# Products of zeros at the opening of TensorE's order: seven in front of the first transposes taken out, three put behind them

## The chip, the cores and the metric

The kernel runs on one core of one Trainium2 chip. The metric is the device time of one execution in microseconds; the time of a kernel is the median of its runs.

## The reference

One decoder layer on x of shape (4, 256, 256): attention with rotary positions and 16 heads, cross attention to a context, and a feed-forward part with eight experts (two chosen per token) and a shared one. Each part has a layer norm in front and a residual around it.

```python
x = x + _L0_attn_ref(_layernorm(x, axis=-1), L0_attn_Wqkv, L0_attn_Wo)
x = x + _L0_xattn_ref(_layernorm(x, axis=-1), ctx_2048, mask_BxS2_bk0)
x = x + _L0_ffn_ref(_layernorm(x, axis=-1), L0_ffn_gate_w, L0_ffn_w1, ..., L0_ffn_sw3)
```

The attention part begins with `qkv = x @ Wqkv` on the normalised rows, which the opening of the kernel works toward:

```python
m = jnp.mean(x, axis=axis, keepdims=True)
v = jnp.var(x, axis=axis, keepdims=True)
return (x - m) / jnp.sqrt(v + eps)
```

## The kernel before

Each engine runs one list of steps, written out by hand in `ORDER` and walked by `steps(engine)`. Engines meet through semaphores only: a step waits for counts that steps of other engines raise. Nothing reorders the steps, so a step whose input is ready still waits behind what stands ahead of it on its engine.

Work is tiled by batch entry `b` (0 to 3, 256 tokens, two tiles of 128 rows). For one entry the attention opens with this sequence:

- `ln1.b`: DVE takes mean and variance of the rows (L591, L594), POOL makes the reciprocal deviation and the shift (L369 to L372)
- `ln1n.b`: ACT writes the normalised rows `xn1` (L447)
- `xt.b`: TensorE transposes `xn1` with four products against `ident` into a bank (L790); it waits for `ln_xn0`, raised by `ln1n.b`. On ACT, `xt.b` is the copy of that bank to `xt_s` (L435)
- `qk.n`: TensorE multiplies `xt_s` by the query and key columns of `wqkv_s` (L796), one step for each of the two token tiles; it waits for that copy and, the first time, for the load of the weights (`w_in`)
- DVE applies the rotation (`rope_c` L646, `rope_s` L649), POOL adds (`rot` L391), ACT and POOL write the stack `stk` (L500, L501, L398, L401), and TensorE transposes the stack (`tr`, L947) for the scores.

TensorE also multiplies zeros. `still` is a tile of zeros that POOL writes first (L356), and `idle_products(bank, n)` issues `n` products `still` x `still` of 128x512 in bfloat16 (L904) whose result nobody reads. Sixteen of them stand ahead of the whole list (L908); in the list, `early.n` is `n` more of them into `ps_tail`, and `late.n` into `ps_qk`. The first transposes write `ps_x1` (bank 0), the products of zeros write `ps_tail` (bank 2).

Later stages are the scores and softmax of four batch entries (`m`, `mt`, `s`, `pv`), the output product, cross attention (`t2`, `xs`, `pt`, `ro`), and the feed-forward part (`up`, L783, and `dn`, L894), which TensorE fills from about 120 us to the end. `mt.n` puts the row maxima into `q_t` by a DMA from `negm_t`. Loads from memory are issued by SP, in its own order; those of the opening wait for no engine.

Of the kernel before, what the change touches and what calls it, by code (L numbers as in the profile page):

```python
# [87 lines left out]
        dn.23 up.24 dn.24 up.25 up.26 dn.25 up.27 dn.26 dn.27 y.1  # L88
    """,
    "PE": """  # L90
        early.4 early.3 xt.0 qk.0 qk.1 early.1 v.0 xt.1 tr.0 tr.1 qk.2 tr.2 tr.3 m.0 tr.4 tr.5 m.1 m.2 tr.6 m.3 tr.7
        qk.3 m.4 m.5 v.1 m.6 m.7 xt.2 m.8 m.9 mt.0 m.10 m.11 early.2 mt.1 early.1 tr.8 tr.9 s.0 s.1 early.1 tr.10
        tr.11 tr.12 qk.4 tr.13 s.2 s.3 tr.14 tr.15 s.4 s.5 m.12 m.13 s.6 m.14 m.15 s.7 m.16 m.17 pv.0 m.18 s.8 m.19
        s.9 m.20 s.10 m.21 pv.1 m.22 m.23 s.11 qk.5 mt.2 tr.16 tr.17 pv.2 tr.18 s.12 s.13 pv.3 s.14 tr.19 s.15 v.2
# [984 lines left out]
```

## Time and profile before

| | us |
|---|---|
| time, median of 3 runs | 271.42 (271.0 to 271.74) |
| span of the profiled execution | 269.6 |
| TensorE products, busy | 256.9 (95% of the span) |
| ACT, busy | 171.5 (64%) |
| DVE, busy | 163.0 (60%) |
| POOL, busy | 121.3 (45%) |

The page gives no other time for the profiled execution than its span, from the first to the last instruction. The median of the runs is 1.8 us above it, which is what lies around the span or differs between executions. Matmuls are pipelined: each record is longer than the distance to the next one, so the cost of one in a row of equals is read from the distance between starts, and not from its record.

### The profile page before, as it was taken

The numbers are of one execution on the slowest core, as the hardware profiler recorded it, in microseconds if no ns is written. First come the engines' busy times: TensorE is split into PE (matmuls) and PEld (weight loads), VectorE is DVE, ScalarE is ACT, GpSimd is POOL, SyncE is SP. The second block draws the span as 40 slices with busy tenths as digits, with TensorE's granted clock in tenths as the row PEclk, the third lists the DMA queues.
The fourth block names the chain that finished last, engine by engine and source line by source line (L and its number), as shares of the span: only waits on it lengthen the run. The fifth ranks groups of instructions, "written<-read, shape, count | busy, mean of one in ns | idle before, by whom it ended". The sixth has DMA issues, their size and how long they took to land.

```text
span 269.6 us, 4787 instructions
## 1 busy us (share of the span) xinstructions
PE 256.9 (95%) x1770; PEld 204.6 (76%) x1770; DVE 163.0 (60%) x337; ACT 171.5 (64%) x288; POOL 121.3 (45%) x131
## 2 busy tenths in 40 slices
PE   7888989989999999999999999989999999999994
PEld 2457756857877778767788888878888887989884
DVE  3379985965768666775482665654644663654653
ACT  8369588988995999999998383177333452232220
POOL 4274573996869739698569156433030000000000
PEclk9999999999999999999999999999999999999999
DMA  7892000000002006100207700000000009800002
GB/s 212 332 409 84 1 2 0 4 6 0 2 0 78 5 0 227 50 5 0 80 2 214 216 0 4 0 0 4 0 0 0 2 29 249 233 0 0 2 1 78
DMA packets 11575, 17.07 MB, mean 63 GB/s; under 512 B 1617, under 2 KB 7953, under 8 KB 11553
## 3 DMA queue, kind: packets, MB, share of 16 engines
q1 hardware_dynamic: 11552, 16.77, 19.3%
q8 instruction: 14, 0.23, 0.3%
q14 instruction: 9, 0.07, 0.1%
HBM read 15.62 MB, written 1.08 MB: 62 GB/s over the span
## 4 chain that ended last, share of the span: by engine, by line
PE 74%; ACT 8%; issue 6%; DVE 5%; DMA 4%; POOL 2%; DVEq 0%; ACTq 0%; POOLq 0%
PE bank L783 25%; PE bank L894 12%; PE bank L796 11%; PE bank L837 4%; PE bank L947 4%; PE bank L790 3%; PE bank L904 3%; PE bank L861 3%; PE bank L823 2%; PE bank L816 2%; PE bank L841 2%; DMA q_t<-negm_t 2%; DMA comb_b<-comb_dram 2%; ACT prob L525 1%; ACT q_t L511 1%
## 5 line engine op out<-in xcount | busy, mean ns | idle before, releaser
L409 POOL TENSOR_TENSOR prob_lo<-prob,prob_hi 128x1536 f16<-128x1536 f32 x16 | 50.3, 3150 | 8.6 <-ACT prob_hi L532 8.6
L783 PE MATMUL bank<-x_hi,w_hi 128*128 128x512 f32 x112 | 45.6, 407 | 0.5 <-DVE h_c L751 0.4
L783 PE MATMUL bank<-x_hi,w_lo 128*128 128x512 f32 x112 | 44.2, 395 | 0.0
L783 PE MATMUL bank<-x_lo,w_hi 128*128 128x512 f32 x112 | 44.1, 393 | 0.0
L765 DVE TENSOR_TENSOR h_lo<-h_c,h_hi 128x512 fp32r<-128x512 f32 x28 | 20.3, 732 | 27.2 <-ACT h_hi L575 27.1
L609 DVE TENSOR_REDUCE negm<-bank 128x2 f32<-128x512 f32 (+1 forms) x48 | 31.5, 685 | 5.0 <-PE bank L818 3.0
L894 PE MATMUL bank<-w_hi,h_hi 128*128 128x256 f32 x112 | 32.7, 292 | 0.4 <-DVE h_lo L765 0.4
L569 ACT ACTIVATE h_s<-bank 128x512 f32<-128x512 f32 x28 | 16.5, 595 | 25.0 <-PE bank L783 24.9
L894 PE MATMUL bank<-w_lo,h_hi 128*128 128x256 f32 x112 | 31.7, 283 | 0.0
L894 PE MATMUL bank<-w_hi,h_lo 128*128 128x256 f32 x112 | 31.7, 283 | 0.0
L575 ACT CAST h_hi<-h_c 128x512 fp32r<-128x512 f32 x28 | 17.2, 618 | 22.4 <-PE bank L894 14.0
L525 ACT ACTIVATE prob<-bank 128x512 f32<-128x512 f32 x48 | 27.2, 595 | 3.1 <-PE bank L841 2.8
L751 DVE TENSOR_TENSOR h_c<-bank,h_s 128x512 f32<-128x512 f32 x28 | 19.3, 688 | 14.3 <-ACT h_s L569 11.4
L783 PEld LDWEIGHTS bank<-x_hi,w_hi 128*128 128x128 f32 x112 | 21.1, 189 | 5.6 <-DVE h_c L751 0.8
L783 PEld LDWEIGHTS bank<-x_hi,w_lo 128*128 128x128 f32 x112 | 21.0, 188 | 5.0
L783 PEld LDWEIGHTS bank<-x_lo,w_hi 128*128 128x128 f32 x112 | 21.1, 188 | 4.0
L532 ACT CAST prob_hi<-prob 128x1536 f16<-128x1536 f32 x16 | 23.6, 1475 | 0.3
L837 PE MATMUL bank<-q_t,k_t 113*128 113x512 f32 (+1 forms) x64 | 22.7, 411 | 0.9 <-DMA q_t<-negm_t 0.6
L796 PE MATMUL bank<-wqkv_s,xt_s 128*128 128x512 f32 (+1 forms) x64 | 22.6, 488 | 0.7 <-ACT xt_s L435 0.7
L894 PEld LDWEIGHTS bank<-w_hi,h_hi 128*128 128x128 f32 x112 | 21.4, 191 | 1.6 <-DVE h_lo L765 1.1
L894 PEld LDWEIGHTS bank<-w_lo,h_hi 128*128 128x128 f32 x112 | 21.4, 191 | 0.5
L894 PEld LDWEIGHTS bank<-w_hi,h_lo 128*128 128x128 f32 x112 | 21.4, 191 | 0.0
(123 smaller groups left out, 540.3 us busy)
## 6 DMA issues: line engine op xcount, KB each, us to landing
w_raw<-w SPq DMA_DIRECT2D x3, 1792.0 KB, 8.9
comb_b<-comb_dram SPq DMA_DIRECT2D x8, 256.0 KB, 5.2
res<-x SPq DMA_DIRECT2D x4, 256.0 KB, 7.4
ctxt_s<-ctx_t SPq DMA_DIRECT2D x4, 256.0 KB, 5.5
ctx_s<-ctx SPq DMA_DIRECT2D x4, 256.0 KB, 5.6
out<-res SPq DMA_DIRECT2D x8, 128.0 KB, 3.1
comb_b<-comb_dram SPq DMA_DIRECT2D x4, 224.0 KB, 4.6
wqkv_s<-wqkv SPq DMA_DIRECT2D x1, 768.0 KB, 5.4
```

Source lines behind the costliest of these rows:

```text
L409: eng.tensor_tensor(prob_lo[:, b % 2], prob[:, b % 2], prob_hi[:, b % 2], ALU.subtract)\
L525: act.activation(prob[:, g % 2, i, :], ps_s[b % 2][:], ACT.Exp, scale=DH ** -0.5)\
L532: act.copy(prob_hi[:, b % 2], prob[:, b % 2]).then_inc(s["p_hi"], 1)
L569: act.activation(h_s[:, m % 2], h1_bank[h_pair(m)][:], ACT.Silu).then_inc(s["hs_ok"], 1)
L575: act.copy(h_hi[:, m % 2], h_c[:, m % 2]).then_inc(s["hhi_ok"], 1)
L609: dve.tensor_reduce(maxes, bk[:].rearrange("p (r k) -> p r k", r=maxes.shape[-1]), AX.X, ALU.max, negate=True).then_inc(s["sm_max"], 1)
L751: ins = dve.tensor_tensor(h_c[:, m % 2], h2_bank[h_pair(m)][:], h_s[:, m % 2], ALU.mult)
L765: dve.tensor_tensor(h_lo[:, m % 2], h_c[:, m % 2], h_hi[:, m % 2].bitcast(F32), ALU.subtract)\
L783: ins = pe.matmul(dst, a(k), c(k), start=(k == 0 and i == 0), stop=(k == kt - 1 and i == 2))
L796: ins = pe.matmul(dst, lhs(k), rhs(k), start=(k == 0), stop=(k == KC - 1))
L837: pe.matmul(ps_s[n % 2][:, c * w:(c + 1) * w], k_t[0:SHIFT + 1, b % 2, j, k0:k0 + P], q_t[0:SHIFT + 1, b % 2, j, :, k0:S], start=(c == 0), ...
L894: ins = pe.matmul(y_tile(t), a[:, m % 2, tok], c[:, j, :], start=(j == 0 and i == 0 and t % 2 == 0), stop=(j == FT - 1 and i == 2), skip_g ...
```

## The change

Only TensorE's list is changed. Two steps of products of zeros, `early.4` and `early.3`, stood ahead of `xt.0`. The first is gone, and `early.3` stands between `xt.0` and `qk.0`. The sixteen products ahead of the list stay. In all there are four products fewer.

```diff
     "PE": """
-        early.4 early.3 xt.0 qk.0 qk.1 early.1 v.0 xt.1 tr.0 tr.1 qk.2 tr.2 tr.3 m.0 tr.4 tr.5 m.1 m.2 tr.6 m.3 tr.7
+        xt.0 early.3 qk.0 qk.1 early.1 v.0 xt.1 tr.0 tr.1 qk.2 tr.2 tr.3 m.0 tr.4 tr.5 m.1 m.2 tr.6 m.3 tr.7
```

On TensorE at the start of its program, `still` is the tile of zeros, `ident` and `xn` are the operands of the first transposes, and `wqkv_s` and `xt_s` those of `qk.0` and `qk.1`:

```order
 L777 UNCONDITIONAL_BRANCH
-L904 MATMUL bank<-still 128x512 x23
+L904 MATMUL bank<-still 128x512 x16
 L790 MATMUL bank<-ident,xn 128x128 x4
+L904 MATMUL bank<-still 128x512 x3
 L796 MATMUL bank<-wqkv_s,xt_s 128x512 x4
 L904 MATMUL bank<-still 128x512
```

The transposes move from behind 23 products of zeros to behind 16, and three products now stand between them and the first real products. No instruction of another engine moves.

## Rows read from the trace of the kernel before

**Rows 1.** Page, parts 1, 2 and 4: busy time, granted clock, chain by engine.
```profile
PE 256.9 (95%) x1770; PEld 204.6 (76%) x1770; DVE 163.0 (60%) x337; ACT 171.5 (64%) x288; POOL 121.3 (45%) x131
...
PEclk9999999999999999999999999999999999999999
...
PE 74%; ACT 8%; issue 6%; DVE 5%; DMA 4%; POOL 2%; DVEq 0%; ACTq 0%; POOLq 0%
```

**Rows 2.** Chain that ended last, its opening and one later piece: start us, us, what.
```profile
9.20 0.45 PE bank L790 x4
9.67 0.59 ACT xt_s L435
...
12.40 0.69 DVE rope_c L646
...
13.84 1.28 POOL rot L391
...
36.26 0.64 PE bank L947 x4
```

**Rows 3.** Timeline, PE: start us, us, line, operation, xcount [idle before <-releaser].
```profile
1.36 7.83 PE L904 MATMUL bank<-still 128*128 128x512 bf16 x23 [1.36 <-POOL still L356]
9.03 0.60 PE L790 MATMUL bank<-ident,xn 128*128 128x128 f32 x4
10.31 3.70 PE L796 MATMUL bank<-wqkv_s,xt_s 128*128 128x512 f32 x8 [0.68 <-ACT xt_s L435]
13.85 0.38 PE L904 MATMUL bank<-still 128*128 128x512 bf16 x1
14.06 1.89 PE L796 MATMUL bank<-wqkv_s,xt_s 128*128 128x256 f32 x8
15.79 0.60 PE L790 MATMUL bank<-ident,xn 128*128 128x128 f32 x4
17.31 1.09 PE L947 MATMUL bank<-ident,stk 128*128 128x128 f32 x8 [0.92 <-POOL stk L401]
```

**Rows 4.** Timeline, PEld (weight loads of TensorE), same columns.
```profile
1.77 0.15 PEld L904 LDWEIGHTS bank<-still 128*128 128x128 bf16 x1 [0.28 <-issue]
...
6.46 0.15 PEld L904 LDWEIGHTS bank<-still 128*128 128x128 bf16 x1 [0.28 <-issue]
6.88 1.83 PEld L904 LDWEIGHTS bank<-still 128*128 128x128 bf16 x9 [0.26 <-issue]
```

**Rows 5.** Timeline, all engines: the weights' issue, ACT and POOL around the transposes.
```profile
1.29 0.45 SPq L301 DMA_DIRECT2D wqkv_s<-wqkv  x1
...
6.11 0.24 POOL L372 TENSOR_SCALAR shift<-shift 128x2 f32<-128x2 f32 x1
...
6.38 1.09 ACT L447 ACTIVATE xn<-res,shift,rstd 128x256 f32<-128x256 f32 x2 [0.49 <-POOL shift L372]
...
10.11 0.23 POOL L372 TENSOR_SCALAR shift<-shift 128x2 f32<-128x2 f32 x1
...
10.37 1.09 ACT L447 ACTIVATE xn<-res,shift,rstd 128x256 f32<-128x256 f32 x2
...
15.14 0.62 ACT L500 CAST stk<-rot 128x512 fp32r<-128x512 f32 x1 [3.67 <-POOL rot L391]
```

**Rows 6.** Page, part 6: issues xcount, KB each, us to landing.
```profile
wqkv_s<-wqkv SPq DMA_DIRECT2D x1, 768.0 KB, 5.4
```

**Rows 7.** Answer on the tile w_raw, 0 to 30 us.
```profile
L469 ACT CAST w_hi<-w_raw x2: 617/618/620, 22.1 to 22.6; 128x512 fp32r<-128x512 f32 x2
L305 SPq DMA_DIRECT2D w_raw<-w x1: 469/469/469, 3.3 to 3.3; - x1
...
DMA to landing us min/median/max: 8.9/10.4/11.9
```

**Rows 8.** Chain that ended last, later: the two longest transfers of the row shift.
```profile
57.87 3.28 DMA q_t<-negm_t
...
113.91 1.94 DMA q_t<-negm_t
```

## The prediction

> **What bounds the kernel now.** I read the page first. TensorE's products are busy for 95% of the span, and 74% of the chain that ended last is TensorE's [rows 1]. So what shortens TensorE's own path shortens the kernel, as long as nobody else has an appointment that does not move with it. The granted clock stands at 9 in every slice, which is 90% or more of full speed [rows 1]; what rate the array itself ran at in the opening is read from the distances between its instructions, below.
>
> Then the opening of the chain of waits. It goes through the products of zeros until the transposes of `xt.0`, which the chain places at 9.20 us, then through ACT's copy `xt_s` at 9.67, the products of `qk.0`, DVE's rotation at 12.40 and POOL's `rot` at 13.84 [rows 2]. The reader is to see that the first useful thing TensorE does is at 9.03 us [rows 3], and that what held it there was no other engine: no idle time stands before the row, it follows the products of zeros directly.
>
> Third, when its input was ready. ACT wrote the normalised rows from 6.38 us for 1.09 us, so they were ready at 7.47 [rows 5]. The transposes began at 9.03 [rows 3]. They stood 1.56 us behind products that compute nothing.
>
> **The products that are taken out.** The weight loads show their pace, one load for each product. From 1.77 to 6.46 us they come every 0.43 us (these are the first and the last of twelve single loads: 4.69 us over 11 distances), and the last nine, merged in the row of 6.88, take 1.83 us in all [rows 4]. With the last of these loads lasting about 0.15 us at most, that is 1.68 to 1.73 us over 8 distances, 0.21 to 0.215 us each. Two more loads stand at 1.36 us, so there are 23. So the array ran at its lower level (1.2 GHz) for the first thirteen products and at the upper one (2.4 GHz) from the fourteenth on: 512 columns in 0.427 us are 1.2 columns per ns, in 0.213 us 2.4. The starts agree: 1.36 + 13 x 0.427 = 6.91 us, and 10 x 0.213 more make 9.04, where the transposes stand at 9.03 [rows 3]. The seven that go were issued after the rise, so they cost 7 x 0.213 = 1.49 us and not 7 x 0.427 = 2.99 us. The first 16 are untouched, and with them the time from 1.36 us to the rise.
>
> The transposes can then issue at 9.03 - 1.49 = 7.54 us. The rows are ready at 7.47, plus some 0.05 us until the waiting engine goes on: the copy starts at 9.67 behind transposes that ended at 9.63 [rows 2, 3], and ACT starts at 6.38 behind a POOL row that ends at 6.35 [rows 5]. That is 7.52 us, which is no later than 7.54. It is close: an eighth product taken out would have brought nothing. If TensorE has to wait a moment, the group itself may last a little longer: four transposes behind idle time took 0.64 us in the chain (piece of 36.26 us [rows 2]), those of `xt.0` with no idle time 0.60 in all [rows 3]. So the gain is between 1.43 us (both) and 1.49 us, and I take 1.45 us, since the two instants lie only 0.02 us apart.
>
> **The products that are put in.** Three stand behind the transposes, where TensorE before sat idle 0.68 us for ACT's copy [rows 3]. A product of zeros takes 0.213 us at the upper level, three take 0.64 us. The transposes give their place on the array free before their record ends: a product that follows them issues some 0.44 us after the first of them (the chain counts 0.45 us for the four [rows 2]). So from the start T of the transposes, the three are issued from T + 0.44 and make room at T + 1.08. In the profile before, the products of `qk.0` began at 10.31, which is 9.03 + 1.28 [rows 3]. They need T + 1.28 in any case, because of the copy of 0.59 us [rows 2]. The cover is 0.20 us long, so these three cost nothing. They would cost something if they ran at the lower level: 3 x 0.427 = 1.28 us would end at T + 1.72, 0.44 us too late. They write bank 2, and the copy reads bank 0, so ACT does not wait for them.
>
> The bounds of that term are therefore 0 and 0.44 us lost; I take 0, as the nearest row (the product at 13.85 us, with the next one issued 0.21 us later at 14.06 [rows 3]) is at the upper level.
>
> **What comes next, and whether it moves too.** `qk.0` would begin at 10.31 - 1.45 = 8.86 us. What it and its followers need from elsewhere doesn't move, so each is compared.
> - The load of `wqkv_s` lands 5.4 us after its issue [rows 6]; SP issues it at 1.3 us [rows 5]. That makes 6.7 us, 2.1 us before it is needed.
> - POOL works on the second normalisation until 10.34 and ACT until 11.46 [rows 5]. POOL's `rot` moves from 13.84 [rows 2] to 12.39 and ACT's first write of the stack from 15.14 [rows 5] to 13.7, both still 2 us behind. The second transposes stood at 15.79 [rows 3] and would come at 14.3, 2.9 us behind ACT's rows.
> - ACT reads `w_raw` first at 22.1 us [rows 7], now 20.6. The load was issued at 3.3 us, and neither of the two loads took over 11.9 us: it lies there by 15.2 [rows 7].
> - The row shifts are DMAs that ACT's `negm_t` releases, so they move with the rest.
>
> Nothing that stays where it was comes last there. From 10.3 us on I expect the same picture 1.45 us further left, up to the end. The sum: 269.6 - 1.45 = 268.15 us of span, and the same 1.8 us around it, 271.42 - 1.45 = 269.97, so **270.0 us**, or 0.53% less. About 0.3% (0.81 us) is what a measurement of this kernel can tell from no change.
>
> **A rule on the clock.** In the one execution profiled, thirteen products were slow [rows 4]. The Trainium skill, "TensorE: Matmul & The Clock Gate", in Part 1, says that the moment at which the clock rises varies between runs of the same kernel, and that one kernel counted 6, 11 or 14 slow products. By its 6 the seven products would have come so early that the wait for ACT hid nearly all of them, an estimate from that page alone. No row here shows a second execution. The mechanism is the first rival.
>
> **Rival 1: in most executions the rise is earlier, and part of the gain is hidden.** Each slow product fewer brings everything behind it 0.213 us forward, before and after. But the changed kernel is already bound by ACT's rows at 7.52, so only the kernel before would profit. With four slow products fewer, its transposes start at 9.03 - 0.85 = 8.18, and the change gains 0.66 us; with seven fewer they start at 7.54, and it gains nothing. For it: the spread of the three times, 0.74 us, could hold such differences. Against it: the profile has no idle time before 9.03. A late first load of x works the same way. Price: 0.2 to 1.1 us gained, 270.3 to 271.2, middle 270.8 us.
>
> **Rival 2: the shift is eaten later.** Two transfers of the row shift stand in the chain with 3.28 and 1.94 us [rows 8], the same kind of DMA, 1.34 us apart. If what makes the long one long is tied to an instant and not to the kernel's progress, a start 1.45 us earlier waits 1.3 us more. Then 271.3 us, the same as before. Against it: both follow ACT's copy of the maxima, and no row here ties them to an instant. The opposite draw would give 1.34 us on top, 268.6 us.
>
> **Rival 3, slower: the array falls back to its lower level.** Place: the stretch from the end of the 16 products to `qk.1`. TensorE has now multiplied 16 times without a pause instead of 23 when it comes to the transposes. If the level is taken back there and stays down as long as at the start, from 1.36 us to about 6.9 [rows 3, 4], 5.5 us run at half the rate, and 2.75 us are lost, less the gain of 1.45: 271.42 + 1.30 = 272.7 us. It decides the sign as soon as the low stretch on TensorE's path lasts over 2.9 us. For it: fewer products ahead. Against it, in rows: before the change TensorE was idle 0.68 us behind `xt.0` and 0.92 us before the row of 17.31, and neither lowered the level: from the product at 13.85 to the next it is still 0.21 us, and the eight transposes at 17.31 took 1.09 us where four took 0.60, so 0.12 for each one more [rows 3]. After the change the idle time at the first place is shorter, some 0.2 us.
>
> **That the change doesn't do what it says** would need the wait for ACT's rows to end at 9.0; the row of 6.38 speaks against that. It is the far end of rival 1.
>
> **How the numbers follow.** My forecast, 269.97 us with 269.5 to 270.5 around it, has a chance of 0.57. Rival 1 has 0.18, at 270.8 us; a third of it lies under 270.6. Rival 2 has 0.13 at 271.3 us, and its opposite draw 0.03 at 268.6. Rival 3 has 0.09, at 272.7 us. Faster by over 0.3% means under 270.6 us: 0.57 + 0.06 + 0.03 = 0.66. Within 0.3%: 0.12 + 0.13 = 0.25, less 0.01 for a part of rival 2 that overshoots, 0.24. Slower: 0.09 + 0.01 = 0.10. The range from 269.3 to 271.5 us takes in the forecast, rival 1 and most of rival 2, and leaves out rival 3, the opposite draw and some tail of rival 2, under 0.2 in all.
>
> **What would show it.** In the profile after, the products of zeros in one run should be 16, ending near 7.7 us; the transposes should start at 7.5 to 7.6; the copy near 8.2; `qk.0` at 8.8 to 8.9 with three products of zeros inside the gap; POOL's `rot` at 12.4 us; the span should be 268.1 us. If the weight loads behind 7 us stand 0.43 us apart, it is rival 3. If all that holds and the span is not shorter, it is rival 2, and a place where the distance between both traces shrinks must be found. If the transposes start at 7.5 but the times hardly differ, other executions rise earlier, and it is rival 1. The prediction is wrong if any load or engine of the opening that I set aside comes last at 8.9 us.

## The result and the profile after

The changed kernel takes 268.79 us (median of 6 runs, 268.65 to 269.09). The kernel before, run beside it, takes 270.91 us (6 runs, 269.75 to 271.74). The ratio is 0.9929, with a 95% interval from 0.9905 to 0.9953. So the change gains 2.1 us against the kernel before beside it, where 1.45 us were forecast, and the time lies under the range. Of the 1.18 us between the forecast of 269.97 and the 268.79, 0.51 come from the starting value, 271.42 in the profiled kernel's three runs against 270.91 here, and 0.67 from the gain.

The page after, with the lines that answer to [rows 1]:

```profile
span 267.3 us, 4780 instructions
...
PE 256.1 (96%) x1766; PEld 204.0 (76%) x1766; DVE 163.0 (61%) x337; ACT 171.5 (64%) x288; POOL 121.2 (45%) x131
...
PE 76%; ACT 8%; issue 6%; DVE 5%; DMA 3%; POOL 2%; DVEq 0%; ACTq 0%; POOLq 0%
```

The span is 2.3 us shorter. TensorE's busy time is 0.8 us shorter, which is the four products. In the chain, DMA went from 4% to 3%.

The timeline of TensorE in the opening (start us, us, line, operation, count), which answers to [rows 3]:

```profile
1.36 6.42 PE L904 MATMUL bank<-still 128*128 128x512 bf16 x16 [1.36 <-POOL still L356]
7.70 0.63 PE L790 MATMUL bank<-ident,xn 128*128 128x128 f32 x4
8.17 0.81 PE L904 MATMUL bank<-still 128*128 128x512 bf16 x3
9.01 3.70 PE L796 MATMUL bank<-wqkv_s,xt_s 128*128 128x512 f32 x8
12.54 0.38 PE L904 MATMUL bank<-still 128*128 128x512 bf16 x1
```

The transposes come at 7.70 instead of 9.03 us and the first real products at 9.01 instead of 10.31, so the opening gained 1.30 us. The products behind the transposes lie in the gap, as forecast. Two more views of the same stretch, the weight loads ([rows 4]) and then ACT and POOL ([rows 5]):

```profile
6.89 0.15 PEld L904 LDWEIGHTS bank<-still 128*128 128x128 bf16 x1 [0.28 <-issue]
7.19 0.10 PEld L904 LDWEIGHTS bank<-still 128*128 128x128 bf16 x1 [0.15 <-issue]
7.67 0.42 PEld L790 LDWEIGHTS bank<-ident,xn 128*128 128x128 f32 x4 [0.38 <-issue]
```

```profile
6.47 1.09 ACT L447 ACTIVATE xn<-res,shift,rstd 128x256 f32<-128x256 f32 x2 [0.57 <-POOL shift L372]
...
8.37 0.59 ACT L435 COPY xt_s<-bank 128x512 f32<-128x512 f32 x1 [0.81 <-PE bank L790]
...
12.54 1.27 POOL L391 TENSOR_TENSOR rot<-rope_c,rope_s 128x512 f32<-128x512 f32 x1 [3.13 <-DVE rope_s L649]
...
13.84 0.62 ACT L500 CAST stk<-rot 128x512 fp32r<-128x512 f32 x1 [3.31 <-POOL rot L391]
```

POOL's `rot` and ACT's first write of the stack both come 1.30 us earlier ([rows 2, 5]: 13.84 and 15.14). From there TensorE and ACT do everything 1.30 us earlier until 56.6 us, where SP issues the row shift of step `mt.2`, at 56.56 instead of 57.87. Then the two traces part. TensorE's first product behind the shift, after:

```profile
56.56 0.56 SPq L311 DMA_DIRECT2D q_t<-negm_t  x1
...
59.00 0.48 PE L837 MATMUL bank<-q_t,k_t 113*128 113x512 f32 x1
```

and before:

```profile
61.20 0.50 PE L837 MATMUL bank<-q_t,k_t 113*128 113x512 f32 x1 [0.64 <-DMA q_t<-negm_t]
```

This product comes 2.20 us earlier and no longer waits. The chain of waits after shows no transfer there at all; where [rows 8] has 3.28 us of DMA, it goes through ACT's copies and TensorE:

```profile
55.85 0.22 PE bank L973 x2
56.07 0.57 issue
56.63 0.65 PE bank L947 x4
57.28 0.02 issue
...
57.36 0.40 ACT q_t L510
...
57.95 0.59 ACT q_t L511
...
58.59 0.66 PE bank L947 x4
59.24 0.24 PE bank L837
```

So of the 2.3 us of span, 1.30 come from the opening, 0.90 from this one place 48 us later, and 0.1 from differences behind it. The question for the experiments is where the 0.90 us come from.

What moves packets around the shift is seen in the DMA view of the stretch from 56.5 to 60.6 us, in 40 slices of 0.1 us each. First the kernel before, then the one after:

```profile
GB/s 0 0 0 0 0 0 0 0 0 0 0 0 0 0 0 0 0 0 0 0 0 0 0 80 160 70 60 20 0 0 0 0 0 10 0 0 0 0 0 0
```

```profile
GB/s 0 0 0 0 0 0 0 0 0 0 80 0 50 80 20 10 0 160 0 0 0 0 0 0 0 0 0 0 0 0 0 0 0 0 0 0 0 0 0 0
```

A row of the shift is 1 KB and shows as 10, so its sixteen rows are the 70, 60, 20 and the lone 10 before, and the 50, 80, 20 and 10 after. The first 80 of each view is a packet of 8 KB of another queue, `q14 instruction`. The slice with 160 is a single packet of the queue that the page calls `q8 instruction`, 16 KB long. Before, it started at 58.99 us, 0.09 us ahead of the first row of the shift, and took 0.99 us; fifteen rows moved meanwhile, and one (the lone 10) only at 59.97, when the packet was over. After, it started at 58.31, when the shift's rows were through. It moved by 0.68 us, not by 1.30.

### The profile page after: what moved, and what is told of

It reads as the page before. It is cut to its first block, busy times and chain, and to the rows that moved or that the text cites. A ratio compares the mean times of both kernels' runs of the same rounds, so it can differ in the third digit from the quotient of the medians.

```text
span 267.3 us, 4780 instructions
## 1 busy us (share of the span) xinstructions
PE 256.1 (96%) x1766; PEld 204.0 (76%) x1766; DVE 163.0 (61%) x337; ACT 171.5 (64%) x288; POOL 121.2 (45%) x131
## 4 chain that ended last, share of the span: by engine, by line
PE 76%; ACT 8%; issue 6%; DVE 5%; DMA 3%; POOL 2%; DVEq 0%; ACTq 0%; POOLq 0%
PE bank L783 25%; PE bank L894 12%; PE bank L796 11%; PE bank L947 4%; PE bank L837 4%; PE bank L790 3%; PE bank L861 3%; PE bank L904 3%; PE bank L823 2%; PE bank L816 2%; PE bank L841 2%; ACT q_t L511 2%; DMA comb_b<-comb_dram 1%; ACT q_t L510 1%; PE bank L818 1%
## 5 line engine op out<-in xcount | busy, mean ns | idle before, releaser
L765 DVE TENSOR_TENSOR h_lo<-h_c,h_hi 128x512 fp32r<-128x512 f32 x28 | 20.9, 751 | 27.2 <-ACT h_hi L575 27.2
```

The costliest lines, as they stand in the source:

```text
L765: dve.tensor_tensor(h_lo[:, m % 2], h_c[:, m % 2], h_hi[:, m % 2].bitcast(F32), ALU.subtract)\
```

## Experiments

Each run stands beside runs of the kernel before, whose median was 270.67 to 270.91 us from one group of runs to the next; so a difference between two changed kernels of different groups is good to some 0.2 us.

Two theories were on record. **F**: a 16 KB load of TensorE's own instructions fell on the shift's packets before the change and held one back. Its place depends on how many instructions stand ahead of it in TensorE's program, and the change took out eight (four products, each with its weight load), so that it now comes after the shift. **G**: the further 0.9 us is a consequence of the earlier opening.

### The four products put back at another place

```diff
-        xt.0 early.3 qk.0 qk.1 early.1 v.0 xt.1 tr.0 tr.1
+        xt.0 early.3 qk.0 qk.1 early.1 v.0 xt.1 early.4 tr.0 tr.1
```

> The changed kernel with the four products of zeros that it lacks put back in TensorE's idle time of 0.92 us ahead of tr.0, where they should cost nothing. The opening then keeps its gain of 1.30 us, but TensorE's program again has as many instructions ahead of the row shift of 57 us as the kernel before. Theory F (the further 0.9 us came from TensorE's instruction load, whose place depends on how many instructions stand ahead of it, no longer falling on the row shift's transfer): the chain shows the shift with some 3.3 us again, the span is 268.3, and the time is 0.4 to 1.0 us above the changed kernel. Theory G (the further 0.9 us is a consequence of the earlier opening alone): the same time as the changed kernel, 268.8.

Measured: 270.04 us (8 runs, 269.69 to 270.31), 1.25 us above the changed kernel; ratio to the kernel before 0.9973, 0.9958 to 0.9988. The copy of the opening stands at 8.38 us, so the opening is kept. The shift is back in the chain:

```profile
56.58 3.62 DMA q_t<-negm_t
```

### The kernel before with four others taken out

```diff
-        m.10 m.11 early.2 mt.1 early.1 tr.8 tr.9 s.0 s.1 early.1 tr.10
+        m.10 m.11 mt.1 tr.8 tr.9 s.0 s.1 tr.10
```

> The kernel before with its opening untouched; the four products of zeros of early.2, early.1, early.1 at 34 to 38 us, which stand in idle time, are taken out instead. TensorE has then as few instructions ahead of the row shift of 57 us as the changed kernel. Theory F: the shift takes some 2.2 us instead of 3.28 and the time is 0.5 to 0.9 us under the kernel before, with an opening that is not a hair earlier. Theory G: no gain, within 0.2 us of the kernel before. If the products at 34 us did keep TensorE's level up, the time is over 1 us longer.

Measured: 270.00 us (8 runs, 269.52 to 270.08) beside 270.67; ratio 0.9967, 0.9954 to 0.9980. The shift left the chain here too. But the profile of this run shows two things more. The weight loads of the opening:

```profile
4.33 0.15 PEld L904 LDWEIGHTS bank<-still 128*128 128x128 bf16 x1 [0.28 <-issue]
4.67 2.90 PEld L904 LDWEIGHTS bank<-still 128*128 128x128 bf16 x14 [0.20 <-issue]
7.70 0.57 PEld L790 LDWEIGHTS bank<-ident,xn 128*128 128x128 f32 x4
```

In this execution the level rose at 4.7 us and not at 6.9, and the transposes of a kernel with all 23 products began at 7.9, not 9.03. That is rival 1 of the prediction, seen. And the sums of busy time by stretch show the granted clock (the column behind the engines):

```profile
35.30:38.70 3.40, 3.40 (x15) 2.79 (x15) 1.76 (x1) 2.75 (x6) 2.22 (x2) 0.50 0.01 2
38.80:60.00 21.20, 19.92 (x181) 14.55 (x179) 15.24 (x29) 17.73 (x28) 14.27 (x7) 1.00 0.01 3
```

From 35.3 to 38.7 us TensorE ran at its lower level (1.2 GHz), having had the idle places that the four products used to fill. Five of the eight runs have a mean clock of 0.991 or 0.992 and take 269.99 to 270.08 us; the three at 1.0 take 269.52 to 269.81. So those products earn about 0.3 us where the level falls, and not the over 1 us that was expected for that case. The gain of 0.7 us agrees with F, but with two other effects in it this run doesn't prove it.

### One part of the change alone

Four products out, three still in front:

```diff
-        early.4 early.3 xt.0 qk.0
+        early.3 xt.0 qk.0
```

> One part of the change alone: four products out in front of the transposes, the other three still in front. The opening gains 4 x 0.213 = 0.85 us. Theory F: as the instructions are as few as in the changed kernel, another 0.5 to 0.9 us come on top, 1.4 to 1.7 us under the kernel before. Theory G: the gain goes with the opening's, 0.85 of 1.30 parts of 2.1, so 1.4 us if it is in proportion and 0.85 us if it comes only from 1.30 on. The pair with e4 decides.

Measured: 268.97 us (5 runs, 268.62 to 269.05), ratio 0.9928, 0.9914 to 0.9942.

No product out, three moved behind:

```diff
-        early.4 early.3 xt.0 qk.0
+        early.4 xt.0 early.3 qk.0
```

> The other part alone: no product is taken out, three stand behind the transposes instead of in front. The opening gains 3 x 0.213 = 0.64 us. Theory F: as many instructions as before the change, so nothing on top, 0.64 us under the kernel before and the shift still at some 3.3 us. Theory G: in proportion, 1.0 us.

Measured: 270.07 us (12 runs, 269.66 to 272.94), ratio 0.9986, 0.9963 to 1.0008. By the medians, the two parts gain 1.7 and 0.6 us; but the interval of the second reaches beyond 1, so its gain is not clear of noise. The first has most of the gain, though it moves the transposes by only one product more than the second.

The profiled execution of the second part is its slowest, 272.94 us, and shows what can follow a held-up shift. The busy sums by stretch:

```profile
56.00:61.90 5.90, 3.74 (x43) 2.52 (x41) 2.72 (x7) 4.23 (x7) 4.92 (x3) 1.00 0.03 7
61.90:65.20 3.30, 3.30 (x34) 2.64 (x33) 1.37 (x3) 2.54 (x5) 1.23 (x2) 0.50 0.00 0
65.30:70.00 4.70, 4.70 (x30) 3.99 (x29) 2.25 (x5) 3.67 (x6) 3.04 (x2) 1.00 0.00 0
```

The shift took 3.96 us, TensorE was idle for over 2 of the 5.9 us ahead of 61.9, and then ran at 1.2 GHz until 65.2. The level fell behind that idle time; that the idle time took it down was not tried. It is what rival 3 had in mind, at a place where the prediction had not looked for it.

### The number of instructions alone

Eight instructions more and not one column more:

```diff
-            idle_products(ps_tail, 16)
+            for _ in range(8):
+                pe.matmul(ps_tail[:, 0:256], still[:, 0:P], still[:, 0:256], start=True, stop=True)
+            idle_products(ps_tail, 12)
```

> The changed kernel in which four of the sixteen products ahead of the list are cut into two of 256 columns each. The columns, TensorE's time and everything it does behind them stay the same; its program has eight more instructions ahead of the row shift of 57 us (four products, each with its weight load), as many as before the change. Theory F (place of the instruction load): the load of TensorE's instructions falls on the shift again, the shift takes over 3 us, and the time is that of the first experiment, 269.7 to 270.3. Theory G (the earlier opening alone): 268.8.

Measured: 269.91 us (12 runs, 269.46 to 270.18), ratio to the kernel before 0.997, 0.9954 to 0.9987, and 1.12 us above the changed kernel. Beside the kernel that has six instructions fewer than the changed one (the run without the three products, below, in the same group of runs) it is 0.96 us longer. This is the cleanest of the tests: same work, same order, opening within 0.1 us. Its waits of TensorE from 50 to 70 us, its piece of the chain, and its DMA in the same 40 slices as above:

```profile
PE bank L837 <- DMA q_t<-negm_t: 0.9, 1, 0.9
```

```profile
56.64 3.55 DMA q_t<-negm_t
```

```profile
GB/s 0 0 0 0 0 0 0 0 0 0 0 80 160 70 60 20 0 0 0 0 0 0 0 0 10 0 0 0 0 0 0 0 0 0 0 0 0 0 0 0
```

The 160 and the lone 10 a microsecond later are back. Theory G falls.

All sixteen cut in two, 32 instructions more than the changed kernel (the same edit with `range(32)` and none left whole):

> As the last, with all sixteen cut in two: 32 instructions more than the changed kernel, 24 more than the kernel before. Theory F: the instruction load comes ahead of the shift, some 2 us before it is issued, and is over when its packets run; the time is that of the changed kernel, 268.6 to 269.2. If more instructions cost time by themselves, or if a load of instructions anywhere near costs, it is 270 or above.

Measured: 270.01 us (12 runs, 269.60 to 271.88), ratio 0.9979, 0.9959 to 0.9999. I was wrong on where the load would go: it started at 57.69 us, 0.08 us earlier than with eight more, still on the shift, which took 3.60 us. TensorE issues the 24 products of `pv.2` with their weight loads, 48 instructions, from 57.5 us on within 0.6 us; that 24 instructions moved the load by so little there I take to be that, but it was not tried by itself. The same was done to the kernel before:

> The kernel before, opening and order untouched, with the first sixteen products cut in two. Theory F: the load moves away from the shift to the early side, and the kernel before gains its part of 0.5 to 1.0 us without any change to its order, 269.7 to 270.2. Theory G: 270.7, no gain.

Measured: 270.35 us (12 runs, 269.61 to 271.93) beside 270.83; ratio 1.0005, 0.9983 to 1.0028. No gain, for the same reason: the load started at 58.03 us, with the shift issued at 56.77 and 3.28 us long. Between them the two runs leave a rival open, called H: that every instruction costs, wherever it stands. Two runs tell it apart.

Far more instructions, enough to bring the load ahead of `pv.2` and of the shift:

```diff
-        xt.0 early.3 qk.0 qk.1 early.1 v.0 xt.1 tr.0 tr.1
+        xt.0 half.6 qk.0 qk.1 half.2 v.0 xt.1 small.8 tr.0 tr.1
...
-            idle_products(ps_tail, 16)
+            for _ in range(16):
+                for c in (176, 176, 160):
+                    pe.matmul(ps_tail[:, 0:c], still[:, 0:P], still[:, 0:c], start=True, stop=True)
...
+                elif part in ("half", "small"):
+                    c = 256 if part == "half" else 64
+                    for _ in range(b):
+                        pe.matmul(ps_tail[:, 0:c], still[:, 0:P], still[:, 0:c], start=True, stop=True)
```

> The changed kernel with its products of zeros cut smaller at the same number of columns (the sixteen in three each, the three behind the transposes and the one at 12.5 us in two) and eight products of 64 columns in the idle time ahead of tr.0: 44 products more, so 88 instructions more on TensorE and nearly no time. In the run with 32 more the load had stayed at 57.7 us, so it was not clear of the shift's packets, against what I expected there. With 88 more it should be asked for ahead of 56.2 us and be over before the packets of the shift run at 57.8. Theory F: the shift is not waited for, the time is back at the changed kernel's, 268.7 to 269.3 (0.1 to 0.3 us for products that cannot go faster than their weight loads). Rival H (any instruction more costs, however placed; the changed kernel is fast because it has few): 270.0 or more.

Measured: 269.14 us (8 runs, 268.49 to 270.88), ratio 0.9948, 0.9926 to 0.9970. The load started at 53.44 us, and in the slices from 56.5 us on there is no 160 and no straggler:

```profile
GB/s 0 0 0 0 0 0 0 0 0 80 0 0 80 60 10 10 0 0 0 0 0 0 0 0 0 0 0 0 0 0 0 0 0 0 0 0 0 0 0 0
```

With 88 instructions more than the changed kernel it has a median 0.8 us under the one with eight more, and its best run is the fastest of the study. Two of its runs are above 270; no profile shows what held these up.

Four instructions more:

> The changed kernel with two of the sixteen products cut in two: four instructions more, half of the way to the kernel before. Theory F has a threshold and no slope: the time is either 268.8 or 269.9 (or executions of both kinds), depending on whether the load falls among the shift's packets. Rival H: 269.3 to 269.4, in every execution.

Measured: 268.74 us (6 runs, 268.60 to 269.25), ratio 0.9929, 0.9915 to 0.9943. The load started at 58.43 us, behind the shift's rows. Four more instructions cost nothing, eight cost 1.1 us: a threshold and no slope. H falls.

### The kernel before with only the load moved

```diff
-        early.4 early.3 xt.0 qk.0 qk.1 early.1 v.0
+        half.8 half.6 xt.0 qk.0 qk.1 half.2 v.0
...
-            idle_products(ps_tail, 16)
+            for _ in range(16):
+                for c in (176, 176, 160):
+                    pe.matmul(ps_tail[:, 0:c], still[:, 0:P], still[:, 0:c], start=True, stop=True)
```

> The kernel before, with the same steps in the same order, and its products of zeros ahead of 14 us cut smaller at the same number of columns (the sixteen in three each, the seven and the one at 13.85 us in two): 80 instructions more than the kernel before, which puts TensorE's instruction load where the run with 88 more than the changed kernel had it, ahead of the shift of 57 us. Theory F: the shift is not waited for in the chain, and this kernel gains some 1.1 us without any earlier transposes by its order, 269.6 to 270.0. What is left to the changed kernel, 0.8 to 1.2 us, is then the opening, and the spread of the kernel before (over 1 us) stays, as it comes from the instant at which TensorE's level rises. Theory G: 270.7.

Measured: 269.63 us (12 runs, 269.07 to 270.91) beside 270.88; ratio 0.9960, 0.9942 to 0.9979. The load started at 53.61 us and the shift of `mt.2` left the chain. The kernel before gains 1.25 us with the same steps in the same order and 80 instructions more. The gain might have been larger: the next load now begins at 112.72 us, on the shift of 112.11, which took 2.67 us where [rows 8] has 1.94.

The fourteen kernels were profiled in one execution each, and these fall in two groups by the number of TensorE's instructions ahead of the shift, counted against the changed kernel. With 6 fewer up to 4 more, and with 88 more (eight profiles), the distance from SP's issue of the shift to the first product behind it is 2.42 to 2.44 us. With 8 to 40 more (six profiles, the kernel before among them) it is 3.32 to 4.00 us, and in each of the six one row of the shift starts within 0.03 us of the end of the 16 KB packet. The packet itself starts 1.69 to 1.96 us behind that issue with 6 fewer to 4 more, in no order of the count, and 1.12 to 1.26 with 8 to 40 more, but for one profile with 1.94 (the three products moved alone). So the count decides whether the row is held; what sets the packet's instant more finely stays open.

### The opening by itself

The changed kernel without the three products behind the transposes:

```diff
-        xt.0 early.3 qk.0
+        xt.0 qk.0
```

> The changed kernel without the three products behind the transposes. If they lie wholly under ACT's copy, as the prediction had it, the opening is unchanged: the copy still comes at 8.4 and the first real product at 9.0. There are six instructions fewer, so TensorE's instruction load comes some 0.4 us later still and stays clear of the shift: 268.8 within 0.2. If the idle time of 0.7 us lets TensorE's level fall in some executions, those are over 1 us longer.

Measured: 268.95 us (6 runs, 268.66 to 269.04), ratio 0.9939, 0.9915 to 0.9963. And with fourteen ahead of the list:

```diff
-            idle_products(ps_tail, 16)
+            idle_products(ps_tail, 14)
```

> The changed kernel with fourteen products ahead of the list instead of sixteen. The prediction said that from seven products taken out on, ACT's normalised rows bind the transposes: the copy of the opening comes no more than 0.15 us earlier, and the time is that of the changed kernel within 0.2 us. If TensorE's level rises later because it has less to do, the opening and the time get longer by 0.3 us or more.

Measured: 268.77 us (6 runs, 268.56 to 268.96), ratio 0.9926, 0.9915 to 0.9937. In this order, the transposes of the two and what they waited for:

```profile
7.76 0.63 PE L790 MATMUL bank<-ident,xn 128*128 128x128 f32 x4 [1.13 <-ACT xn L447]
```

```profile
7.70 0.63 PE L790 MATMUL bank<-ident,xn 128*128 128x128 f32 x4 [1.26 <-ACT xn L447]
```

TensorE stood idle for over a microsecond ahead of them, and they start where the changed kernel has them. The three products behind cost nothing and gained nothing that was measured, and two more taken out in front bring nothing. ACT's rows bind the opening: the transposes start 0.14 and 0.15 us behind their end (6.53 + 1.09 = 7.62 against 7.76, and 6.46 + 1.09 = 7.55 against 7.70).

## Why the prediction was wrong, point by point

- **What bounds the kernel, and that the seven products were on the path**: right. The transposes came forward by 1.33 us, and the order of TensorE and ACT with them, by 1.30 us, up to 56.6 us.
- **The size of the opening's gain**: 1.45 us forecast, 1.30 found in the profiles. The term that was mis-sized is the wait for ACT's rows. I gave 0.05 us from their end to the transposes, from two other pairs; in this profile it is 0.14 us, and 0.14 or 0.15 in those of the two runs above whose transposes waited over a microsecond. With four products out and three still in front it was 0.05 (7.49 to 7.54); why it differs stays open. In this execution the rows were also 0.09 us later (6.47 against 6.38).
- **The three products behind the transposes at nothing**: right, shown by the run without them.
- **"Nothing that stays where it was comes last there ... the same picture 1.45 us further left, up to the end"**: this is the step that failed. I compared loads of data and engines, and took the row shift as something that moves along: it is released by ACT. Its release does move along. Its length doesn't stay the same, since one of its rows can be held behind a packet of TensorE's instruction loads, and whether it is follows the count of instructions. The shift fell from 3.28 us in the chain to no place in it, and TensorE gained 0.90 us in the profiles. Same work with eight instructions more costs 1.12 us in the medians, 269.91 against 268.79.
- **Rival 2's opposite draw** had the right place and a time near the measured one (268.6) at a chance of 0.03, and partly by luck: it added 1.34 us to 1.45 from a start at 271.42, where the medians give 1.1 and 0.9 from 270.91. The two transfers that it compared were also not alike, the one of 57.87 us has sixteen rows of 1 KB, the one of 113.91 eight. Nor is the load tied to an instant, as the rival had it, but to TensorE's count of instructions. I took the difference between 3.28 and 1.94 us as chance, and wrote that no row tied the transfers to an instant. I had not asked what else moved in those microseconds; the page's part 3 names a queue for instructions, and the DMA view of the stretch would have shown the 16 KB packet.
- **Rival 1** is real but not a rival to the rest. The rise came between 4.6 and 6.9 us in four profiles of kernels with the opening of before (in two of them its products cut smaller), and their first copy of `xt_s` stood at 9.67, 8.55, 8.58 and 8.81 us; in the profile of the changed kernel and of the runs with its opening, the copy stands between 8.28 and 8.5. So the opening gains between 0.2 and 1.3 us, by the execution. In the medians the whole opening is worth about 0.9 us: 270.83 for the kernel before against 269.91 for the changed one with the load put back. The times of the kernel before spread over 2 us and those of the changed one over 0.4, which the instant of the rise could explain; it is not shown. Against it, the eight runs with the opening of before and four products fewer behind spread over 0.56 us, and the runs with the changed opening and 32 or 88 instructions more over 2.3 and 2.4.
- **Rival 3** did not happen at its place. A fall of the level showed in two other kernels, at 35 and at 62 us.

The sum by medians: 0.9 us for the opening and 1.1 us for the shift, 2.0 of the 2.1 us. The split is rough: the shift's piece of the chain is 3.28 us in the profile of the kernel before and 3.55 in that of the changed one with the load put back, so up to 0.3 us may belong to the opening. The forecast's 1.45 us were too many for the first and lacked the second.

## What to carry to other kernels

A change in the number of instructions on one engine can move its later instruction loads, and a small transfer that somebody waits for can end a microsecond sooner or later by that, far from the edit; before forecasting "all the rest moves along", set the instruction queues' packets beside each short transfer on the chain. To tell such an effect from what the edit does at its own place, change the number of instructions and keep the columns: cutting products of zeros in two did that here and left the opening where it was within 0.1 us. And work that fills the time ahead of a wait should be sized by when the awaited data come, with a look at several executions where TensorE's level rises in that stretch.

## What the runs showed of the hardware

The 16 KB instruction packets take 0.9 to 1.7 us in these profiles, and a row of 1 KB can wait until one is over: the last row of the shift moved at 59.97 us behind a packet of 58.99, and at 59.00 behind one of 57.77. That this queue feeds TensorE is read from its packets: with eight instructions more on TensorE this one moved from 58.31 to 57.77 us, while the packet of the other instruction queue stayed at 57.6. The Trainium skill, "Runtime: NRT & Kernel Launch", in "Instruction fetch mechanics", says that engines refill their instructions in blocks of 16 KiB by a DMA queue of their own, and that the cost is mostly hidden. The size agrees with the packets here, 16,384 bytes each. For TensorE itself no wait for them shows between 50 and 70 us, but the cost came out at 1.1 us on another queue's transfer, so it was not hidden at this place. In one profile (the three products moved alone) the row was held until 60.26 us behind a packet that itself began only at 59.35, 0.45 us after the other rows were through. In the run with four instructions more, the packet began 0.44 us after the shift's last row and held nothing. So the order in which the packets were asked for may decide, and not the overlap in time; that was not tried. Nor does the trace say which DMA engine a packet ran on: that the held row shared one with the 16 KB is read from the instants alone.
